# Narrow attention: stack rows of up to three products by one load, ones made by two engines, first moments over four sequences

### What does this kernel compute?

```python
x = x + attn(layernorm(x), Wqkv, Wout)          # the stages around it are left out

qkv = jnp.einsum('btd,ed->bte', x, Wqkv)
q, k, v = jnp.split(qkv, 3, axis=-1)
q, k, v = (to_heads(q), to_heads(k), to_heads(v))           # 16 heads of 8
scores = jnp.einsum('bhqd,bhkd->bhqk', q, k) * scale
scores = jnp.where(causal, scores, -jnp.inf)
weights = jax.nn.softmax(scores, axis=-1)
y = jnp.einsum('bhqk,bhkd->bhqd', weights, v)
y = y.transpose(0, 2, 1, 3).reshape(Bz, Tz, D_MODEL)
return jnp.einsum('btd,ed->bte', y, Wout)
```

### What does the change do?

Three things change in `attention_stage`. The order of the six products in the stack is such that q part 0 meets k parts 0, 1, 2, then q part 1 meets k parts 0, 1, then q part 2 meets k part 0; a block of up to three products is filled by one load for q (the same rows repeated) and one for k (consecutive parts), for each half of the heads. VectorE fills two of the four `kst` with ones at the start of the stage, GpSimd the other two in frame -3, step 5, and SyncE waits for each pair apart. The first turn of the moments covers four sequences, and GpSimd takes the power of the second turn in frame -1, ahead of the normalisation of sequence 4.

```diff
@@ -34,9 +34,10 @@
 LAG_T, LAG_V = 3, 4
 PRING, SRING, TRING = 4, 2, 2
 
-QPART = (0, 0, 1, 0, 2, 1)
-KPART = (0, 1, 0, 2, 0, 1)
+QPART = (0, 0, 0, 1, 1, 2)
+KPART = (0, 1, 2, 0, 1, 0)
 NBLK = len(QPART)
+BLOCKS = ((0, 3), (3, 2), (5, 1))
 MASKED = -3.0e38
 
 
@@ -322,7 +323,7 @@
     HALF, ROWS, MROWS = 64, NBLK * 8, 3
     FRONT = 4
     FIRST_FRAME, LAST_FRAME = -FRONT, NB + 2
-    EARLY, LATE = slice(0, 2 * TT), slice(2 * TT, NT)
+    EARLY, LATE = slice(0, FRONT * TT), slice(FRONT * TT, NT)
     with ExitStack() as ctx:
         st = Scope(nc, ctx, name)
         sb, ps, sem = st.sb, st.ps, st.sem
@@ -355,6 +356,7 @@
 
         moments_sems(st)
         w_in, zeroed = sem("weights_in"), sem("zeroed")
+        ones_made, late_ones_made = sem("ones_made"), sem("late_ones_made")
         wc_ready, wc_copied = sem("weights_multiplied"), sem("weights_copied")
         ja_ready, ja_read = sem("scalar_job_ready"), sem("scalar_job_read")
         jd_ready, jd_read = sem("vector_job_ready"), sem("vector_job_read")
@@ -413,14 +415,14 @@
         if bias:
             wloads += [(bq, w["bq"]), (bk, w["bk"]), (bv, w["bv"]), (bo, w["bo"])]
         WIN = 16 * len(wloads)
-        NIN = 4 * NBLK
+        NIN = 4 * len(BLOCKS)
 
         with nc.Block() as block:
             @block.sync
             def _(sp):
                 sp = Engine(sp)
                 load_weights(sp, w_in, wloads)
-                sp.wait_ge(zeroed, 1 + 2 * NSTACK)
+                sp.wait_ge(ones_made, NSTACK // 2)
 
                 def maxima_in(j):
                     sp.wait_ge(ja_read, A.past("m", 0, j))
@@ -439,12 +441,17 @@
                                      parts[:, par, :, half * T:(half + 1) * T]).then_inc(parts_out, 16)
                     sp.wait_ge(e_ready, UN * (j - NSTACK + 1))
                     sp.wait_ge(parts_out, 32 * (j + 1))
-                    for i in range(NBLK):
+                    if j >= NSTACK // 2:
+                        sp.wait_ge(late_ones_made, NSTACK // 2)
+                    for i, n in BLOCKS:
                         for hh in range(2):
                             at = HALF * hh + 8 * i
-                            for dst, part, half in ((qst, QPART[i], 0), (kst, KPART[i], 1)):
-                                src = scr[par, half, part].rearrange("(h d c) t -> h d c t", h=2, d=8)
-                                sp.dma_start(dst[buf][at:at + 8, :, :], src[hh]).then_inc(st_in[buf], 16)
+                            q = scr[par, 0, QPART[i]].rearrange("(h d c) t -> h d c t", h=2, d=8)[hh]
+                            k = scr[par, 1, 0:n].rearrange("a (h d c) t -> h a d c t", h=2, d=8)[hh]
+                            sp.dma_start(qst[buf][at:at + 8 * n, :, :],
+                                         q.unsqueeze(0).broadcast_to([n, 8, NPAIR, T])).then_inc(st_in[buf], 16)
+                            sp.dma_start(kst[buf][at:at + 8 * n, :, :], k
+                                         ).then_inc(st_in[buf], 16)
 
                 for f in range(FIRST_FRAME, NB):
                     if 0 <= f + 1 < NB:
@@ -517,8 +524,6 @@
                     c = Chain(pool, zeroed, 1 + 2 * i)
                     c(nc.gpsimd.memset(vp[i][:, :, :, :], 0.0))
                     c(nc.gpsimd.memset(vp[i][:, :, :, 8:9], 1.0))
-                for i in range(NSTACK):
-                    nc.gpsimd.memset(kst[i][:, :, :], 1.0).then_inc(zeroed, 1)
                 def cut(p):
 
                     pool.wait_ge(exp_done, p + 1)
@@ -537,8 +542,11 @@
                         if rope:
                             rotated_sum(f + FRONT)
                         split_parts(f + FRONT)
+                    if (f, r) == (FIRST_FRAME + 1, 5):
+                        for i in range(NSTACK // 2, NSTACK):
+                            nc.gpsimd.memset(kst[i][:, :, :], 1.0).then_inc(late_ones_made, 1)
                     if r == (6 if causal else 0) and 2 <= f + 1 + FRONT < NB:
-                        if not later:
+                        if not later and f + 1 == 0:
                             moments_pool(pool, g, st, 1, LATE)
                             moments_done(pool, st, 1)
                             later = True
@@ -740,7 +748,9 @@
                 dve = Engine(dve)
                 v_ = nc.vector
                 halves_vector(dve, g, st, g.X, EARLY)
-                moments_vector(dve, g, st, 1e-5, 2 * TT, tiles=EARLY)
+                moments_vector(dve, g, st, 1e-5, FRONT * TT, tiles=EARLY)
+                for i in range(NSTACK // 2):
+                    v_.memset(kst[i][:, :, :], 1.0).then_inc(ones_made, 1)
                 dve.wait_ge(w_in, WIN)
                 if bias:
                     dve.wait_ge(wc_ready, 1)
@@ -805,7 +815,7 @@
 
                 for f, r in steps:
                     if (f, r) == (FIRST_FRAME + 1, 5):
-                        halves_vector(dve, g, st, g.X, LATE, 7)
+                        halves_vector(dve, g, st, g.X, LATE)
                         moments_vector(dve, g, st, 1e-5, NT, 1, tiles=LATE)
                     if unit(f, r) is not None:
                         maxima(unit(f, r))
```

### Where does the old version spend its time?

One profiled execution on the slowest core, in us unless ns is written; L12 is line 12 of the kernel. 1 busy time (PEld: TensorE's weight loads), 2 busy tenths in 40 slices (PEclk: granted clock), 3 DMA queues, 4 the chain that ended last, 5 costly groups with the idle time before them and its releaser, 6 DMA issues. The chain is left out here.

```text
span 3613.6 us, 66912 instructions
## 1 busy us (share of the span) xinstructions
PE 2761.8 (76%) x21298; PEld 1713.8 (47%) x21298; DVE 2358.4 (65%) x5596; ACT 1930.4 (53%) x4611; POOL 1902.7 (53%) x2717
## 2 busy tenths in 40 slices
PE   1566556666558879858857887979999999758877
PEld 0343333343324446524433445646767777634446
DVE  2677777777557748845636765876566666556655
ACT  0788888888626641125525662104455444525546
POOL 5777777777644311055554422116555555765547
PEclk9967776667679989969968998989999999869989
DMA  2222222122033300034313320010000000024310
GB/s 56 43 37 53 43 37 53 43 37 53 10 72 71 71 25 1 3 74 75 69 36 70 72 50 21 1 41 1 0 0 0 0 0 0 14 49 75 75 37 25
DMA packets 166252, 135.17 MB, mean 37 GB/s; under 512 B 24720, under 2 KB 150480, under 8 KB 165712
## 3 DMA queue, kind: packets, MB, share of 16 engines
q1 hardware_dynamic: 165968, 131.65, 18.1%
HBM read 90.14 MB, written 39.85 MB: 36 GB/s over the span
## 5 line engine op out<-in xcount | busy, mean ns | idle before, releaser
L754 DVE TENSOR_REDUCE s_negmax<-s_S 128x4 f32<-128x1024 f32 (+1 forms) x512 | 549.8, 1087 | 259.9 <-PE s_S L630 130.7
L688 ACT ACTIVATE s_probsT<-s_S 128x1024 f32<-128x1024 f32 (+1 forms) x512 | 466.6, 918 | 331.2 <-PE s_S L651 328.7
L1516 POOL TENSOR_TENSOR s_ww<-s_ww,s_dd 128x512 f32<-128x512 f32 (+1 forms) x128 | 249.0, 1946 | 178.0 <-ACT s_ww L1705 174.3
L957 POOL TENSOR_TENSOR s_probs<-s_probs,s_rinv 128x512 f32<-128x512 f32 (+1 forms) x128 | 188.4, 1472 | 249.2 <-DVE s_rinv L1211 246.6
L224 POOL TENSOR_TENSOR rstd<-rstd,neghalf 128x8 f32<-128x8 f32 (+3 forms) x36 | 76.3, 2120 | 409.6 <-DVE rstd L206 344.5
L1100 ACT ACTIVATE s_probs<-s_S,s_negmax 128x256 f32<-128x256 f32 (+1 forms) x512 | 209.5, 434 | 146.4 <-DVE s_negmax L1201 146.4
L526 POOL TENSOR_SCALAR_AFFINE_SELECT s_probsT<-s_probsT 128x512 f32<-128x512 f32 x256 | 162.5, 639 | 235.6 <-ACT s_probsT L688 233.1
L2043 PE MATMUL s_Y<-s_w,s_hid 128*128 128x512 f32 x512 | 230.3, 592 | 0.0
L651 PE MATMUL s_S<-s_qst,s_kst 51*128 51x256 bf16 (+1 forms) x2048 | 187.9, 264 | 48.8 <-DVE s_negmax L754 28.7
L1201 DVE TENSOR_REDUCE s_negmax<-s_S 128x4 f32<-128x512 f32 (+1 forms) x128 | 122.4, 956 | 133.2 <-PE s_S L1043 130.1
L1732 ACT ACTIVATE s_probs<-s_probs,s_low 128x256 f32<-128x256 f32 (+1 forms) x512 | 189.7, 441 | 29.7 <-DVE s_low L1870 29.7
(11 more groups left out here) (331 smaller groups left out, 7460.9 us busy)
## 6 DMA issues: line engine op xcount, KB each, us to landing
s_kst<-scratch SPq DMA_DIRECT2D x1152, 32.0 KB
scratch<-s_parts SPq DMA_DIRECT2D x128, 192.0 KB, 2.3
s_qst<-scratch SPq DMA_DIRECT2D x768, 32.0 KB
scratch<-s_parts SPq DMA_DIRECT2D x32, 384.0 KB, 3.1
s_qst<-scratch SPq DMA_DIRECT2D x192, 64.0 KB
X<-x SPq DMA_DIRECT2D x4, 512.0 KB, 6.2
s_qst<-s_mT SPq DMA_DIRECT2D x128, 12.0 KB
s_w<-moe_w SPq DMA_DIRECT2D x2, 1024.0 KB, 5.0
```

What stands on the lines that cost most here:

```text
L688: nc.scalar.activation(probsT[:, p % PRING, :, 0:n], scores_view("e", p)[:, :, 0:n], ACT.Exp).then_inc(exp_done, 1)
L754: v_.tensor_reduce(out=negmax[:, j % 2, t, :, 2 * c4:2 * c4 + 2], in_=view, axis=AX, op=ALU.max, negate=True).then_inc(max_ready, 1)
L957: nc.gpsimd.tensor_tensor(pr, pr, rinv[:, r, :].unsqueeze(2).broadcast_to([P, HC, nk]), ALU.mult).then_inc(norm_done, 1)
L1516: nc.gpsimd.tensor_tensor(x, x, dd[:, u % DRING, 0:nk], ALU.add).then_inc(arg_ready, 1)
```

### How fast was the old version?

| | us |
|---|---|
| time, median of three runs (lowest to highest) | 3614.17 (3610.62 to 3614.93) |
| the profiled execution: its time | 3615.27 |
| its span in the profile | 3613.6 |
| TensorE matmul busy | 2761.8 (76%) |
| VectorE busy | 2358.4 (65%) |
| ScalarE busy | 1930.4 (53%) |
| GpSimd busy | 1902.7 (53%) |
| hardware DMA queue, packets' time as a share of 16 engines' span | 18.1% |

### Faster or slower?

About level: a run takes 0.44% more time than it did.

The kernel after takes 3628.74 us (median of 11 runs, 3623.46 to 3645.97), the kernel before 3614.17 (3610.03 to 3615.56): a ratio of 1.0044, interval 1.0031 to 1.0056. It is slower by 0.44%, where 3580 us was forecast. The profiled execution has a span of 3629.9 us against 3613.6.

The account below looks back on a forecast made before the run. The prediction took TensorE's wait for sequence 2's normalised input, at the start of the four narrow attention stages, as the limit. From 3614 us it took 40 for earlier starts and added 6 for the power: 3580 us, range 3566 to 3595.

Parts of the forecast that it names:

- Where the kernel was held up: Start of the four narrow attention stages: TensorE waits for sequence 2's normalised input, longest single wait 22.5 us.
- The first scores follow the transpose: Narrow stage starts: the first scores stand behind sequence 2's transpose in TensorE's order; it comes 9.2 or 10.7 us earlier.
- The front: Starts of the four narrow stages: earlier normalisation of sequence 2 and fewer ones save 2 x 9.2 + 2 x 10.7 = 40 us.
- the moved power: Power over the remaining 24 tiles, about 4 us, ahead of sequence 4's normalisation: charged 1.5 us a stage, 6 in all.
- I count nothing there: Stack loads: halved, they bring stacks sooner, but bytes and 512-byte pieces stay and mid-stage nothing waits for stacks; no gain.
- Halving the loads halves the 8 us of issue: Stack loads: 24 issues of 0.29 us with gaps take 8 us a sequence; the number of loads is halved.
- The other side: Loads spread worse over engines or stalling the queue: 1 us in each of 64 sequences, 64 us, giving 3644; slower: 0.03.
- VectorE's own ones fall into its idle time: Start of the narrow stages: the ones that VectorE now fills cost no time.
- two late fills of GpSimd: Causal stages: two fills, half of 7.03 us, stand before the normalisation; the second split should end some 3.5 us earlier.

### Why was the prediction wrong?

The main cause of the slower time is the shape of the new loads. Their outermost dimension is the number of products, and by the packet counts the triples run on 3 DMA engines and the pairs on 2, where every load ran on 8. Put into the kernel before by themselves, the 12 loads cost 30.4 us (3642.52 against 3612.15); the rest of the change by itself gave 14.8 back (3597.37); the sum, +15.6, is the measured +14.6 within its interval. With only the order of rows turned, so that the same 12 loads have eight features outermost, the kernel takes 3577.79 us, 0.94% faster than before instead of 0.44% slower. If a load always takes the same first engines, which no trace here shows, the busiest engine carries this much of a sequence's 768 KB of stacks. (The Trainium skill, "DMA: Bandwidth & Descriptors", section "Why a DMA increments its semaphore by 16 and not by 1", states that it does.) The write in the table is that of sequence 1's parts to DRAM, issued behind sequence 0's loads in the first narrow stage; all kernels but the first have the other two parts of the change as well.

| kernel | loads | KB on the busiest engine | write behind the first loads, us | ratio |
|---|---|---|---|---|
| before | 24 | 96 | 4.75 | 1 |
| 12 loads, eight features outermost | 12 | 96 | 2.81 | 0.9906 |
| triples on 8 engines, pairs on 2 | 12 | 192 | 5.98 | 0.9936 |
| after: triples on 3, pairs on 2 | 12 | 272 | 7.48 | 1.0044 |

The order is that of the KB, but not the proportion: turning the triples alone took off 45% of the difference in KB and 78% of that in time.

Point by point:

- *Where the kernel was held up: TensorE waits for sequence 2's input, which waits for the statistics of 28 tiles.* Right. The transpose of sequence 2 came 8.7 us earlier in the first narrow stage (31.9 for 40.6 us after its start) and 10.6 in the last (22.3 for 32.9), where 9.2 and 10.7 were forecast; over the four stages together it came 40 us earlier, as forecast.
- *The first scores follow the transpose.* This holds only while the stacks are there. In the last stage the scores followed 9.0 us behind it (3.2 before), 5.73 of them a wait for the stack, and were ahead of before by 4.8 us and not 10.6: 31.3 us after the stage's start for 36.1.
- *The front gives 40 us, less 6 for the moved power: 34.* The term was sized too large, as an earlier transpose was booked as time saved. By itself, with the 24 loads of before, the front gave 14.8 us. TensorE's waits for the maxima's transfer grew from 20.2 to 28.9 us and for the stacks from 0.3 to 13.6, 22 us together. In the first stage the maxima were ready at 1028.24 but stood until 1033.90 behind loads that SyncE was still issuing. Freed of the statistics, the path ran into waits of up to 4.8 us for a stack and 7.8 for the maxima; the forecast moved one wait and left the next out. In the kernel after nothing of the 40 us was left when the first maxima came back: the first scores that need them started 6 us later than before, summed over the four stages (46.5 earlier with eight features outermost).
- *The moved power costs 1.5 us a stage.* In the kernel after it lies hidden behind the wait for the maxima. With eight features outermost, where that wait is gone, TensorE waited 6.1 and 5.8 us for sequence 4's input behind it in the two rotary stages and not at all in the causal ones.
- *"I count nothing there" for the loads, as their bytes and pieces stay.* This is the step that failed and decided the sign. Bytes and pieces stayed, but not the engines: packets under 512 bytes fell by 8,959, which is what loads on 3, 2 and 8 engines in place of 8 leave out. The measured price of these loads was 30.4 us. With eight features outermost the same loads would have been worth 19.6 us more than the 24 (3577.79 for 3597.37). That this kernel lands on the forecast 3580 us is luck: it is another kernel than the one forecast, and about 15 us of its gain come from the front and 20 from the loads, not 34 and nothing.
- *Halving the loads halves the 8 us of issue.* Wrong too: loads of several products mostly took 0.60 to 0.72 us each to issue, those of one 0.29, so 12 took 7 us. The extra dimension does it and not the size: 24 loads of the old size with one more source dimension took 0.60 us each, and the kernel 3873 to 3909 us. In these kernels each load also runs on 4 or 2 engines and not 8, by the packet counts; going from 2 to 4 gave back 37 us of 297.
- *The other side: "loads of three products could be spread worse over the engines".* That was the cause. It was named, but "slower" as a whole was given 0.03, though the access patterns in the diff show the outermost 3 and 2. Its price of 64 us was about twice the 30.4 measured.
- *VectorE's own ones fall into its idle time; in the causal stages two late fills of GpSimd stand before the normalisation.* Right: 1.76 us each on VectorE ahead of its first work on a projection, and in the last stage 3.54 us on GpSimd between the split of sequence 1 and the normalisation of sequence 2. In the first stage GpSimd fills at 1004.01, while it would have waited for sequence 2, but not quite for nothing: a small VectorE instruction beside it took 3.96 us and ended with it, where the same took 0.48 with eight features outermost, and VectorE's next work on sequence 2 began some 0.7 us late.

What stays open: which engines a load uses was not observed, and no run changes the number of engines without the order of rows. The run with two engines could not price an engine's rate, as SyncE's issues held it back. And the late transfers at the starts are not all of the loss. In the profiled executions the four narrow stages together took 6 us more than before up to the first scores that need the maxima, and 15 us more behind them, 11 of which fall in the third narrow stage. There the same number of matmuls was busy 239.5 us in place of 231.0, at a mean granted clock of 0.94 in place of 0.98; what lowered it was not tested.

### What carries over to other kernels?

Merging loads paid here only while the outermost dimension of the pattern stayed long: 12 loads with 3 and 2 outermost cost 30.4 us, with 8 outermost they gained 19.6. When a repeated or stacked dimension goes to the outside, reorder the rows so that the long one stays there. A sum over rows does not mind their order, and the issues took no longer for it. Where only the loads change, the difference in small packets on the page of the profile tells how many engines they lost together. And when a wait is removed, look up when the next input on that path lands before the whole wait is booked as gain.

### What did the runs show of the hardware?

- Every engine that takes part in a load leaves one packet under 512 bytes, by the counts: with the 24,720 of before as the base, the shapes give 18,576, 17,040, 15,760 and 15,504 for the other patterns, and 18,576, 17,041, 15,761 and 15,504 were counted.
- SyncE takes 0.29 us to issue a load of 8 rows whose source is one plain run of rows, and 0.60 for the same bytes in one dimension more; 96 KB in that form took 0.64 to 0.84, mostly about 0.7. The kernels with 24 such issues a sequence were 7 to 8% slower.
- The same 768 KB in 12 loads on 8 engines kept the queue less busy than in 24: 14.4% for 18.1% of 16 engines' span, and the write behind them was done in 2.81 us for 4.75. A lower share is not a faster queue: on 3, 2 and 8 engines it was 13.4%, and the write took 7.48.
- The power on GpSimd over 24 tiles took 4.18 us and over 28 tiles 4.81, so 0.16 us a tile.
- While GpSimd filled two stacks with ones (1004.01 to 1007.55), a VectorE instruction over 128x24 elements took 3.96 us and ended at 1007.58; the same one took 0.48 in the kernel with eight features outermost.
